# A Perceiver layer on one core: the last context block loaded as quadrants and again as rows

### What is the reference?

```python
x = x + xattn(layernorm(x), ctx)          # softmax(q @ ctx.T) @ ctx, q = layernorm(x)
x = x + attn(layernorm(x), w_qkv, w_dense)  # 32 heads, 8 kv heads, causal, head dim 128
x = x + ffn(layernorm(x), W_gate, W_up, W_down)  # (silu(x @ Wg.T) * (x @ Wu.T)) @ Wd.T
```

### What does the change do?

Context block 3 is loaded by quadrants into its slot, VectorE turns its four units, ScalarE takes their highs and GpSimd their lows. The same rows are loaded a second time, as rows, after the first two weight blocks, for `late_values`. Since VectorE turns 32-element groups, the split of the 512 columns into units is now every fourth column, in the other context blocks and in the first layernorm's output too. The number of products is the same.

```diff
--- before.py
+++ after.py
@@ -57,6 +57,7 @@
     EARLY_BLOCKS = RAW_SLOTS + EARLY_SLOTS
     NU = NB * TB
     NC = NCTX * TB
+    NX = NC - TB
     last_unit = {k: b * TB + TB - 1 for b, k in enumerate(BLOCKS)}
 
 
@@ -68,10 +69,10 @@
         return WHOLE_MOST if kind in "kv" else WHOLE_LEAST
 
     whole = [u % TB < whole_units(u // TB) for u in range(NU)]
-    is_ctx = [u < NC for u in range(NU)]
-    n_turned = [u - NC for u in range(NU)]
+    is_ctx = [u < NX for u in range(NU)]
+    n_turned = [u - NX for u in range(NU)]
     n_split = [sum(not w for w in whole[:u]) for u in range(NU)]
-    n_low = [n - NC for n in n_split]
+    n_low = [n - NX for n in n_split]
     n_whole = [sum(whole[:u]) for u in range(NU)]
     whole_list = [u for u in range(NU) if whole[u]]
     split_units = [u for u in range(NU) if not whole[u]]
@@ -133,21 +134,32 @@
         xpT_sb = flat[:, SK:2 * SK].rearrange("p (b n) -> p b n", b=NCTX)
         early = flat[:, 2 * SK:2 * SK + EARLY_SLOTS * TB * BW].rearrange("p (s t n) -> p s t n", s=EARLY_SLOTS, t=TB)
 
-        def raw_slot(b):
-
-            if b < EARLY_BLOCKS:
-                return b, (raw[:, b] if b < RAW_SLOTS else early[:, b - RAW_SLOTS]), None
-            s = (b - EARLY_BLOCKS) % RAW_SLOTS
-            return s, raw[:, s], (b - EARLY_BLOCKS if b < EARLY_BLOCKS + RAW_SLOTS else b - RAW_SLOTS)
-
-        def raw_count(b):
-            before = raw_slot(b)[2]
-            parts = 4 if b >= NCTX else 0 if b == 0 else 1
+
+        ROWS = ("rows", NCTX - 1)
+        LOADS = BLOCKS[:RAW_SLOTS] + [ROWS] + BLOCKS[RAW_SLOTS:]
+
+        def raw_slot(n):
+
+            if n < EARLY_BLOCKS:
+                return n, (raw[:, n] if n < RAW_SLOTS else early[:, n - RAW_SLOTS]), None
+            s = (n - EARLY_BLOCKS) % RAW_SLOTS
+            return s, raw[:, s], (n - EARLY_BLOCKS if n < EARLY_BLOCKS + RAW_SLOTS else n - RAW_SLOTS)
+
+        def raw_count(n):
+            before = raw_slot(n)[2]
+            parts = 4 if n >= NCTX - 1 and LOADS[n] != ROWS else 0 if n == 0 else 1
             return 16 * parts + (0 if before is None else raw_count(before))
 
+        def load_of(b):
+
+            return LOADS.index(BLOCKS[b])
+
+        last_load = LOADS.index(ROWS)
+        value_rows = [raw[:, b] for b in range(NCTX - 1)] + [raw_slot(last_load)[1]]
+
 
         area = raw[:].rearrange("p s t n -> p (s t n)")
-        last_slot = raw_slot(NB - 1)[0]
+        last_slot = raw_slot(load_of(NB - 1))[0]
         tail_at = [n for k in range(RAW_SLOTS) if k != last_slot for n in range(k * TB, k * TB + TB)]
 
         def tail(n):
@@ -234,10 +246,16 @@
 
             if kind == "dense":
                 rows, q0 = w_dense, i * BW
+            elif kind == "ctx":
+                rows, q0 = ctx_in[0][i * BW:(i + 1) * BW], 0
             else:
                 rows = {"q": w_qkv[0:HD], "k": w_qkv[HD:HD + KVD], "v": w_qkv[HD + KVD:]}[kind][i * BW:(i + 1) * BW]
                 q0 = 0
             return rows[:, q0 + q * P:q0 + (q + 1) * P].rearrange("(j b) d -> b j d", b=32)
+
+        def every_fourth(rows):
+
+            return rows.rearrange("p (m c) -> p c m", c=TB)
 
         def wait_unit_ready(eng, u):
             if is_ctx[u]:
@@ -297,15 +315,15 @@
 
         @block.sync
         def _(sp):
-            for b, (kind, i) in enumerate(BLOCKS):
-                slot, dst, old = raw_slot(b)
-                if old is not None and old < NCTX:
-                    sp.wait_ge(x_pv_done, old + 1 if old < NCTX - 1 else NCTX + 1)
+            for n, (kind, i) in enumerate(LOADS):
+                slot, dst, old = raw_slot(n)
+                if old is not None and old < NCTX - 1:
+                    sp.wait_ge(x_pv_done, old + 1)
                 elif old is not None:
-                    wait_block_turned(sp, old)
-                if kind == "ctx":
+                    wait_block_turned(sp, BLOCKS.index(LOADS[old]))
+                if kind == "rows" or kind == "ctx" and i < NCTX - 1:
                     src = ctx_in[0][i * BW:(i + 1) * BW].rearrange("(t p) n -> p t n", p=P)
-                    if b == 0:
+                    if n == 0:
                         for t in range(TB):
                             sp.dma_start(dst[:, t, :], src[:, t, :]).then_inc(ctx0_landed[t], 16)
                     else:
@@ -315,7 +333,7 @@
                     part = dst[32 * q:32 * q + 32].rearrange("p t n -> p (t n)").rearrange("p (j d) -> p j d", d=P)
                     sp.dma_start(part, quadrant_src(kind, i, q)).then_inc(raw_landed[slot], 16)
             sp.wait_ge(x_pv_done, NCTX + 1)
-            wait_block_turned(sp, EARLY_BLOCKS - 1)
+            wait_block_turned(sp, BLOCKS.index(LOADS[EARLY_BLOCKS - 1]))
             sp.dma_start_transpose(gate_w, w_gate).then_inc(gate_landed, 16)
             sp.dma_start_transpose(up_w, w_up).then_inc(up_landed, 16)
             sp.dma_start_transpose(down_f16, w_down).then_inc(down_landed, 16)
@@ -343,7 +361,7 @@
                                     pattern=[[-1, P]], channel_multiplier=1).then_inc(consts_ready, 1)
             nc.gpsimd.affine_select(out=mask[:], in_=mask[:], compare_op=ALU.is_ge, fill=MASKED, base=0,
                                     pattern=[[-1, P]], channel_multiplier=1).then_inc(consts_ready, 1)
-            done = [NC]
+            done = [NX]
 
             def lows_to(n):
                 for u in range(done[0], min(n, NU)):
@@ -367,7 +385,7 @@
             done = [0]
 
             def transposes_to(n):
-                for u in range(done[0], min(n, NC)):
+                for u in range(done[0], min(n, NX)):
                     b, c = divmod(u, TB)
                     if c == 0:
                         pe.wait_ge(raw_landed[b], raw_count(b))
@@ -375,9 +393,9 @@
                         pe.wait_ge(lo_ready, u - TP_BANKS + 1)
                     for t in range(TB):
                         last = nc.tensor.transpose(tp_of[u][:, t * P:(t + 1) * P],
-                                                   raw[:, b, t, c * P:(c + 1) * P], ident[:])
+                                                   every_fourth(raw[:, b, t, :])[:, c], ident[:])
                     last.then_inc(unit_transposed, 1)
-                done[0] = max(done[0], min(n, NC))
+                done[0] = max(done[0], min(n, NX))
 
             def warm_up(n, out):
 
@@ -388,7 +406,7 @@
 
                 pe.wait_ge(ctx0_landed[t], 16)
                 for c in range(TB):
-                    mm = nc.tensor.transpose(tp_of[c][:, t * P:(t + 1) * P], raw[:, 0, t, c * P:(c + 1) * P], ident[:])
+                    mm = nc.tensor.transpose(tp_of[c][:, t * P:(t + 1) * P], every_fourth(raw[:, 0, t, :])[:, c], ident[:])
                     if t == TB - 1:
                         mm.then_inc(unit_transposed, 1)
 
@@ -489,16 +507,17 @@
             def early_values(b):
                 pe.wait_ge(x_pT_copied, b + 1)
                 for t in range(TB):
-                    mm = nc.tensor.matmul(x_early[:], xpT_sb[:, b, t * P:(t + 1) * P], raw[:, b, t, :],
+                    mm = nc.tensor.matmul(x_early[:], xpT_sb[:, b, t * P:(t + 1) * P], value_rows[b][:, t, :],
                                           start=(b == 0 and t == 0), stop=(b == NCTX - 2 and t == TB - 1))
                 mm.then_inc(x_pv_done, 1)
 
             def late_values(b):
                 pe.wait_ge(x_pT_copied, b + 1)
+                pe.wait_ge(raw_landed[raw_slot(last_load)[0]], raw_count(last_load))
                 for n in range(2):
                     s = slice(n * D // 2, (n + 1) * D // 2)
                     for t in range(TB):
-                        mm = nc.tensor.matmul(x_late[n][:, s], xpT_sb[:, b, t * P:(t + 1) * P], raw[:, b, t, s],
+                        mm = nc.tensor.matmul(x_late[n][:, s], xpT_sb[:, b, t * P:(t + 1) * P], value_rows[b][:, t, s],
                                               start=(t == 0), stop=(t == TB - 1))
                     mm.then_inc(x_pv_done, 1)
 
@@ -635,15 +654,15 @@
         @block.scalar
         def _(act):
             act.dma_start(x_sb[:], x[0]).then_inc(x_landed, 16)
-            done, turned_done = [0], [NC]
+            done, turned_done = [0], [NX]
 
             def highs_to(n):
-                for u in range(done[0], min(n, NC)):
+                for u in range(done[0], min(n, NX)):
                     act.wait_ge(unit_transposed, u + 1)
                     if u >= WT_SLOTS:
                         act.wait_ge(unit_used, u - WT_SLOTS + 1)
                     nc.scalar.activation(wt_hi[:, u % WT_SLOTS, :], tp_of[u][:], ACT.Copy).then_inc(hi_ready, 1)
-                done[0] = max(done[0], min(n, NC))
+                done[0] = max(done[0], min(n, NX))
 
             def turned_highs_to(n):
                 for u in range(turned_done[0], min(n, NU)):
@@ -662,8 +681,9 @@
             for n in range(2):
                 norm_high(0, n, xT_hi)
             highs_to(2)
-            for u in range(NC):
+            for u in range(NX):
```

(24 more changed lines are left out.)

### Where does the old version spend its time?

One profiled execution on the slowest core, in us unless ns is written; L12 is line 12 of the kernel. 1 busy time (PEld: TensorE's weight loads), 2 busy tenths in 40 slices (PEclk: granted clock), 3 DMA queues, 4 the chain that ended last, 5 costly groups with the idle time before them and its releaser, 6 DMA issues.

```text
span 158.0 us, 2461 instructions
## 1 busy us (share of the span) xinstructions
PE 151.4 (96%) x801; PEld 109.1 (69%) x803; DVE 99.7 (63%) x244; ACT 94.8 (60%) x218; POOL 73.1 (46%) x68
## 2 busy tenths in 40 slices
PE   6799999999989999999999999999999988999993
PEld 2468887455657677868797877778697764455992
DVE  0476869988568585877887889787843236114332
ACT  3074548917025776896968959595976110997320
POOL 2100000399713776597796969879697101000000
PEclk9999999999999999999999999999999999999999
DMA  5999999999999999999999999999999970000001
GB/s 126 345 400 335 222 223 220 222 223 220 223 223 222 224 224 221 224 223 226 231 231 233 229 231 240 252 259 233 270 259 185 289 177 0 4 0 0 0 0 66
DMA packets 66444, 31.35 MB, mean 198 GB/s; under 512 B 23040, under 2 KB 64256, under 8 KB 66432
## 3 DMA queue, kind: packets, MB, share of 16 engines
q1 hardware_dynamic: 66288, 30.94, 96.4%
q10 hardware_dynamic: 144, 0.26, 0.6%
HBM read 25.43 MB, written 0.26 MB: 163 GB/s over the span
## 4 chain that ended last, share of the span: by engine, by line
PE 83%; issue 7%; DMA 3%; DVE 2%; POOL 2%; ACT 1%; POOLq 0%
PE bank L445 12%; PE bank L461 8%; PE bank L463 8%; PE bank L462 8%; PE bank L599 8%; PE bank L397 8%; PE bank L492 7%; PE bank L541 5%; PE bank L558 4%; PE bank L377 3%; DMA x_sb<-in_x 3%; PE bank L501 2%; PE bank L622 2%; PE bank L620 2%; POOL wt_lo L352 2%
## 5 line engine op out<-in xcount | busy, mean ns | idle before, releaser
L352 POOL TENSOR_TENSOR wt_lo<-turned_split,wt_hi 128x512 fp32r<-128x512 f32 x56 | 70.4, 1285 | 43.8 <-ACT wt_hi L653 43.7
L653 ACT ACTIVATE wt_hi<-turned_split 128x512 fp32r<-128x512 f32 x56 | 33.5, 622 | 0.2 <-DVE turned_split L781 0.2
L781 DVE STREAM_TRANSPOSE turned_split<-raw 128x512 f32<-128x512 f32 x49 | 32.1, 683 | 0.0
L461 PE MATMUL bank<-wt_hi,xT_hi 128*128 128x512 f32 x42 | 21.7, 516 | 0.0
L722 ACT ACTIVATE p_sb<-p_sb,s_negmax 128x128 f32<-128x128 f32 x32 | 12.5, 391 | 8.8 <-DVE s_negmax L879 8.8
L463 PE MATMUL bank<-wt_hi,xT_lo 128*128 128x512 f32 x42 | 16.5, 394 | 0.0
L462 PE MATMUL bank<-wt_lo,xT_hi 128*128 128x512 f32 x42 | 16.5, 392 | 0.0
L445 PE MATMUL bank<-turned_whole,xT_full 128*128 128x512 f32 x32 | 16.1, 595 | 0.1
L781 DVE STREAM_TRANSPOSE turned_whole<-raw 128x512 f32<-128x512 f32 x19 | 12.8, 680 | 1.4 <-PE bank L445 1.3
L788 DVE TENSOR_TENSOR wt_lo<-bank,wt_hi 128x512 fp32r<-128x512 f32 x16 | 10.6, 686 | 4.3 <-ACT wt_hi L645 4.2
L645 ACT ACTIVATE wt_hi<-bank 128x512 fp32r<-128x512 f32 x16 | 9.1, 602 | 6.8 <-PE bank L377 6.8
(11 more groups left out here) (122 smaller groups left out, 287.8 us busy)
## 6 DMA issues: line engine op xcount, KB each, us to landing
raw<-in_L_attn_w_qkv SPq DMA_DIRECT2D x36, 256.0 KB, 6.7
raw<-in_L_attn_w_dense SPq DMA_DIRECT2D x32, 256.0 KB, 6.6
raw<-in_ctx SPq DMA_DIRECT2D x3, 1024.0 KB, 9.8
ffn_wt<-in_L_attn_w_qkv SPq DMA_DIRECT2D x12, 256.0 KB, 7.0
raw<-in_ctx SPq DMA_DIRECT2D x4, 256.0 KB, 4.3
x_sb<-in_x ACTq DMA_DIRECT2D x1, 256.0 KB, 4.1
out<-raw SPq DMA_DIRECT2D x2, 128.0 KB, 1.8
ffn_wt<-in_L_ffn_W_gate SPq DMA_TRANSPOSE x1, 11.4
```

Of the source, the lines that this page charges most:

```text
L352: nc.gpsimd.tensor_tensor(wt_lo[:, n_split[u] % WT_SLOTS, :], turned(u), wt_hi[:, n_split[u] % WT_SLOTS, :].bitcast(F32), ALU.subtract).th ...
L461: nc.tensor.matmul(dst[:], hi, w_hi, start=first, stop=False)
L653: nc.scalar.activation(wt_hi[:, n_split[u] % WT_SLOTS, :], turned(u), ACT.Copy).then_inc(turned_hi_ready, 1)
L781: nc.vector.transpose(turned(u).rearrange("p (j b) -> p j b", b=32), part).then_inc(unit_turned, 1)
```

### How long did it take before?

| | before |
|---|---|
| median of 3 runs | 159.61 us (159.56 to 159.84) |
| the profiled execution: its time, its span | 159.86 us, 158.0 us |
| TensorE (PE) busy | 151.4 us, 96% |
| VectorE (DVE), ScalarE (ACT), GpSimd (POOL) busy | 99.7, 94.8, 73.1 us |
| moved by DMA | 31.35 MB, mean 198 GB/s |
| DMA busy, in tenths, 40 slices of 3.95 us | 5999999999999999999999999999999970000001 |

### Faster or slower?

The kernel now needs 3.4% more time.

The changed kernel took 165.39 us (median of 4 runs), 159.73 us before: a ratio of 1.0335, 95% interval 1.0293 to 1.0378. It is 5.7 us slower; the forecast was 162.6 us with a range of 160.6 to 165.0, and the time lies just outside it.

The account below looks back on a forecast made before the run. The prediction took TensorE to bound the stretch through scores and values until VectorE's addition to x at 42.13 us. It summed 159.6 + 2.6 (later last addition) + 0.4 (later weight blocks) = 162.6 us, range 160.6 to 165.0.

Parts of the forecast that it names:

- 1.76 us of transposes are saved, but the lows by GpSimd take it back, 0.5 us net loss: Context units 12 to 15: TensorE saves 4 x 0.44 us, but GpSimd's lows make the last product end 0.5 us later.
- 4.7 us of transfers stand in front of block 7: Transfer queue: block 3 as quadrants plus its second copy delay block 7's landing by 4.7 us, from 35.71 to near 40.4.
- VectorE turns block 7 before it adds, so the landing sets the start: VectorE, in program order: block 7's turns end at 42.9, so the last addition starts near 44.7, 2.6 us later.
- about 2.2 us up to the last addition: VectorE after block 7's turns: the additions to x and statistics between them, up to the last addition's start.
- TensorE nearly full, so the shift stays: Main loop after the additions: TensorE has almost no idle time, so the 2.6 us later start is not recovered.
- 0.4 us for the weight blocks that come later: Main loop: later weight blocks arrive 4.7 us later against a loop 2.6 us later; 0.4 us added.

### Why was the prediction wrong?

The direction and the main mechanism were forecast; the size was not. It said 162.6 us, 160.6 to 165.0, and the kernel took 165.4 us, 5.7 us more than before. Two steps failed: the delay of the weight block behind the extra transfers was mis-sized (4.7 us forecast, 6.3 measured), and the half clock behind TensorE's new hole had no term (1.3 us).

**The main cause.** The last context block is loaded twice, once by quadrants (four transfers in 512-byte pieces) and once as rows. This delays the last weight block that VectorE prepares ahead (block 7) by 6.3 us, from 35.71 to 41.99 us. VectorE turns that block before it adds the attention output to x, so the second layernorm and the first weight product begin 4.2 us later, though the values were done 2.4 us before the last addition. With the second copy left out (the late values then read what the quadrants left in its place, in as many products) the kernel took 161.9 us; with the copy put in and the turning left to TensorE it took 163.7 us. The kernel before took 159.9 us beside them.

**Step "1.76 us of transposes are saved, but the lows by GpSimd take it back, 0.5 us net loss".** Right in kind: GpSimd's lows come every 1.25 us and TensorE waits 2.3 us for them. Lows are the low parts of the operands that are split into high and low. The size was too small: the values, which are the products with the softmax weights, start 1.5 us later than before (29.22 against 27.74), not 0.5. What was missed: an operation that reads every fourth fp32 column is slower. VectorE's turn takes 1.0 us instead of 0.62 to 0.67, the first layernorm's halves 0.52 us each instead of 0.41, TensorE's load of a context tile 0.21 us instead of 0.14. The Trainium skill, Advanced Engine Details and Errata, section SBUF Cachelines, says that reads that go to another 16-byte line each time are slowed, and every fourth fp32 is such a read; the traces agree for both engines. With neighbouring columns VectorE's turn fell to 0.62 us a unit and the kernel still took 164.9 us, so this was not what set the end. Once block 7 is late, the later values do not set it either; without the second copy they do, and cost 2.0 us.

**Step "4.7 us of transfers stand in front of block 7".** This is the first step that failed, a term that was mis-sized: 6.3 us measured. The forecast charged one MiB at 222 GB/s for both, the quadrants in place of rows and the second copy together. With the copy as rows as the only addition to the transfers, block 7 landed at 40.35, 4.6 us later: the copy alone costs as much as a quadrant block, although it moves in part at 287 to 334 GB/s against 222 for quadrants. The switch of block 3 to quadrants comes on top, 41.99 - 40.35 = 1.6 us. So the rows' speed does not reach the block behind them in full. The windows of the changed kernel show the rate below 222 GB/s, 207 and 218, right after the fast stretch:

```profile
26.00:28.00 2.00, 1.72 (x10) 1.39 (x10) 1.45 (x3) 2.00 (x7) 1.50 (x2) 1.00 1.06 334
28.00:30.00 2.00, 2.00 (x13) 1.48 (x12) 1.38 (x4) 1.36 (x4) 0.00 (x0) 1.00 1.14 287
30.00:35.00 5.00, 5.00 (x13) 2.28 (x12) 2.61 (x5) 3.51 (x9) 3.49 (x3) 1.00 1.17 207
35.00:40.00 5.00, 5.00 (x16) 2.33 (x15) 2.74 (x6) 1.44 (x3) 2.83 (x4) 1.00 0.98 218
```

Windows from the start to the landing of block 7 show where part of it went. They are, in order, of the kernel before, of the one with the copy and TensorE's turns, and of the changed one (the last number is the mean GB/s):

```profile
0.00:35.64 35.64, 33.52 (x163) 22.27 (x164) 24.69 (x49) 18.61 (x37) 7.28 (x15) 1.00 1.09 257
0.00:40.27 40.27, 38.33 (x176) 26.14 (x177) 25.01 (x49) 20.09 (x39) 9.90 (x17) 1.00 1.07 260
0.00:41.90 41.90, 38.27 (x162) 25.37 (x163) 26.39 (x49) 20.22 (x39) 14.91 (x21) 1.00 1.07 250
```

That is 9.2 MB before and 10.5 MB in both others, 1.3 MB more, while the copy is 1.05 MB. So about 0.26 MB more of the loads that stand behind block 7 in the queue had moved when it landed (0.07 us before its first turn), 1.2 us at 222 GB/s (an estimate from these rows). Before, too, 9.2 MB had moved where the eight blocks and x make 8.7 MB. So the loads of one queue overlap, and part of the time that the rows' speed saved went to later ones. Why more of them ran ahead with the copy, and where the rest of the difference went, stays open.

**Step "VectorE turns block 7 before it adds, so the landing sets the start".** Right. The forecast's own sum does not close here: turns until 42.9 and "about 2.2 us up to the last addition" give 45.1 and not 44.7. Measured, the last addition starts 1.5 us after the turns' end (44.49 to 46.02). The normalisation behind it took 0.3 us more than before, for which there was no term. With four units fewer prepared in advance, the last addition followed the values at once (44.73 us, released by TensorE). That kernel took 164.4 us all the same; 3.3 us were lost later, probably by its smaller stock, which no run shows.

**Step "TensorE nearly full, so the shift stays".** The shift stayed, but something was added that the forecast had no term for: after 3.1 us of waiting the granted TensorE clock stood at half, 0.50, over the first weight products, and the stretch from the layernorm's transposes to the first projection's took 7.19 us instead of 5.89: 1.3 us. With twelve more filler matmuls in the hole the stretch took 5.90 us. This is the second step that failed. It is the size in one execution: of four of the changed kernel, the one with a mean clock of 1.00 took 164.3 us, the others 165.0 to 165.5.

**Step "0.4 us for the weight blocks that come later".** Nothing of the kind in the changed kernel: after block 7 its VectorE waits for no transfer.

The sum in one execution: 4.2 us of later start and 1.3 us at the lower clock are the 5.5 us between the spans. The forecast had 2.6 + 0.4 = 3.0 us: 1.6 us too little for the start, 1.3 us for the clock not there, 0.4 us too much for the later blocks. By leaving parts out: 2.0 us remain without the second copy (the chain through VectorE, ScalarE and GpSimd), 3.3 us hang on the copy, the clock among them.

### What carries over to other kernels?

Work moved off the busiest engine to free ones can bring nothing if its operands must come over a transfer queue that is already full: before counting the saved matmuls, find the next consumer that has nothing to spare in the queue, here the block that VectorE already awaited by 0.68 us, and what stands behind that wait in program order. Charge an extra load at the slowest rate seen in the stretch where it goes (here 4.6 us for one MiB), and a load that changes to the slower form on top of it (here 1.6 us). Where a new wait opens a hole of microseconds on TensorE, reckon with the matmuls behind it at half clock, as they were here in some executions and not in others.

### What did the runs show of the hardware?

- Reading with a step of four fp32 elements: VectorE's 128x512 transpose 1.0 us against 0.62 to 0.67, TensorE's 128x128 fp32 weight load 208 against 140 ns (medians), while its matmul hardly changed (283 against 272 ns).
- Quadrants, 512 bytes a piece, moved at 222 GB/s, rows of 2 KB at up to 400 GB/s in the first 14 us. The Trainium skill, DMA: Bandwidth & Descriptors, section "Why small descriptors are slow (HBM only)", names a fixed cost per packet and per descriptor; the direction agrees. By its 3 cycles a packet and 32 bytes a cycle a 512-byte piece would lose some 16%, 3 of 19 cycles, an estimate from that page; the measured loss is 44% (1 - 222/400). So the size of the pieces alone does not account for it, and no run separates it from the other difference: each quadrant transfer goes to 32 partitions, the rows go to 128.
- Loads that one queue issues in order overlap as they move: when the awaited weight block had landed, about 0.26 MB more of the loads behind it had moved with the second copy than without (10.5 - 9.2 MB, less 1.05 for the copy).
- VectorE's normalisation of two 128x256 halves behind the last addition took 0.95 us in the four kernels in which GpSimd's lows ran some 0.5 us into it, and 0.61 us in the three in which they ran less than 0.2 us into it or had ended. That the one slows the other is likely from this and was not tested alone.
- A hole of 3.1 to 3.9 us in TensorE's work was followed by half clock in both profiles of the changed kernel (0.50 from 49 to 51 us in the one shown); a hole of 2.6 us in the kernel with two copies and TensorE's turns was not in the profiled execution, while its three others had a mean clock of 0.989. The first hole (1.3 to 1.7 us, in front of GpSimd's first low) was followed by half clock in three of the six profiles that have it. So whether a hole of this length costs the clock differs between executions.
